# A new lead-in order, later text transposes and re-ordered last iterations in a two-layer attention kernel

**Profile.** How to read it: one execution, slowest core, us unless ns; L and a number is a source line. 1 busy time by engine, 2 the same in 40 slices (tenths; PEclk the granted TensorE clock), 3 DMA queues, 4 the chain that set the end, 5 groups by cost and what they waited for, 6 DMA issues and landing times.

```text
span 623.8 us, 14586 instructions
## 1 busy us (share of the span) xinstructions
PE 568.5 (91%) x6010; PEld 445.4 (71%) x6010; DVE 417.5 (67%) x1041; ACT 259.2 (42%) x513; POOL 242.2 (39%) x280
## 2 busy tenths in 40 slices
PE   5747998999899999999999999999999999999786
PEld 2525776787687787777767678787787787877566
DVE  5663886888589778755666657667576576573754
ACT  2223452543445354242454443544435435424242
POOL 4626345341327144234455333543543335416000
PEclk9767999999799999999999999999999999999999
DMA  8740220100000000000000000001001010010001
GB/s 298 220 156 7 69 69 3 68 9 3 1 9 10 3 2 1 1 2 2 2 1 3 2 1 31 2 1 32 2 2 31 1 32 2 1 31 2 8 27 60
DMA packets 10606, 18.82 MB, mean 30 GB/s; under 512 B 1902, under 2 KB 7966, under 8 KB 10541
## 3 DMA queue, kind: packets, MB, share of 16 engines
q1 hardware_dynamic: 9869, 17.84, 8.9%
q0 software_dynamic: 672, 0.05, 0.2%
HBM read 12.94 MB, written 3.74 MB: 27 GB/s over the span
## 4 chain that ended last, share of the span: by engine, by line
PE 81%; DVE 12%; ACT 3%; DMA 2%; issue 1%; SPq 0%; POOL 0%; ACTq 0%; DVEq 0%
PE psA L490 37%; PE psS L545 14%; PE psO L623 9%; PE psO L490 8%; PE psN L634 4%; DVE mtop L901 3%; PE psN L644 2%; PE psS L563 2%; DVE probs L893 2%; PE psA L499 2%; DMA hid<-z 1%; PE psA L579 1%; ACT q_full L755 1%; PE psA L724 1%; DMA cols<-in_cols 1%
## 5 line engine op out<-in xcount | busy, mean ns | idle before, releaser
L1167 POOL TENSOR_SCALAR q_half<-q_full,parity 128x456 f32<-128x456 f32 x64 | 91.1, 1435 | 111.6 <-ACT q_full L755 90.2
L893 DVE TENSOR_TENSOR probs<-psS,mask 114x912 f32<-114x912 f32 x64 | 67.8, 1100 | 22.0 <-PE psS L545 21.9
L901 DVE TENSOR_REDUCE mtop<-psS 114x8 f32<-114x912 f32 x64 | 67.9, 1103 | 9.8 <-PE psS L545 9.7
L775 ACT ACTIVATE probs<-psS 114x912 f32<-114x912 f32 x64 | 56.1, 929 | 21.1 <-PE psS L545 21.1
L545 PE MATMUL psS<-q_half,k_full 32*114 32x228 f32 x1024 | 64.4, 366 | 0.0
L623 PE MATMUL psO<-probs,v_ext 114*32 114x114 f32 x2048 | 64.0, 266 | 0.0
L1167 POOL TENSOR_SCALAR k_half<-k_full,parity 128x456 f32<-128x456 f32 x32 | 45.2, 1423 | 41.3 <-ACT k_full L755 41.3
L623 PEld LDWEIGHTS psO<-probs,v_ext 114*32 114x32 f32 x2048 | 48.1, 111 | 13.2 <-issue 7.8
L789 ACT ACTIVATE avT<-psO 128x456 f32<-128x456 f32 x64 | 35.2, 550 | 51.0 <-PE psO L623 50.9
L1159 POOL TENSOR_TENSOR rstd<-ve,nhalf 114x4 f32<-114x4 f32 x16 | 16.5, 1032 | 93.3 <-DVE mneg L880 83.0
L545 PEld LDWEIGHTS psS<-q_half,k_full 32*114 32x114 f32 x1024 | 46.1, 174 | 6.8 <-issue 5.6
(11 more groups left out here) (251 smaller groups left out, 1400.9 us busy)
## 6 DMA issues: line engine op xcount, KB each, us to landing
xin<-in_xin SPq DMA_DIRECT2D x9, 896.0 KB, 6.2
out<-hid SPq DMA_DIRECT2D x7, 308.0 KB
hid<-z SPq DMA_DIRECT2D x9, 128.0 KB, 2.6
out<-hid SPq DMA_DIRECT2D x7, 144.0 KB
wraw<-in_w_proj SPq DMA_DIRECT2D x2, 384.0 KB, 3.6
rows<-in_rows SPq DMA_DIRECT2D x1, 512.0 KB, 7.4
gath<-in_coeff,idx POOLq DMA_INDIRECT x20, 2.6
out<-hid SPq DMA_DIRECT2D x4, 77.0 KB
```

The source lines that it names most:

```text
L775: nc.scalar.activation(of_pair(probs[s % 2], p), pair(p), ACT.Exp).then_inc(probs_ready.of(g).sem, 1)
L893: nc.vector.tensor_tensor(of_pair(probs[s % 2], p), pair(p), mask[:].unsqueeze(1).unsqueeze(1).broadcast_to([T, 2, SLOTS, T]), ALU.mult).t ...
L901: nc.vector.tensor_reduce(mtop[s][:, 2 * p:2 * p + 2], pair(p), AX.X, ALU.max).then_inc(max_done.sem, 1)
L1167: ins = nc.gpsimd.tensor_scalar(half[tensor][g % 2][:, cc, par], full[tensor][g % 2][:, cc], parity[:, par:par + 1], None, ALU.mult)
```

**Old kernel.**

| What | Value |
|---|---|
| time, median of 3 runs | 624.86 us (624.51 to 628.1) |
| the profiled execution, its own time | 625.79 us |
| its span in the trace | 623.8 us |
| TensorE (PE) busy | 568.5 us, 91% |
| VectorE (DVE) busy | 417.5 us, 67% |
| ScalarE (ACT) busy | 259.2 us, 42% |
| GpSimd (POOL) busy | 242.2 us, 39% |
| mean granted TensorE clock | 0.968 of full speed |
| chain that ended last | PE 81%, DVE 12%, ACT 3%, DMA 2% |
| moves of an image block into `hid` | 9, median 2.6 us from issue to landing |

**Reference program.**

```python
# 36 image tokens per sample, 768 -> 256, and one class token
z = layernorm(patches, ln1_g, ln1_b) @ W_proj + b_proj
z = concat([cls, layernorm(z, ln2_g, ln2_b)]) + pos_emb
# 77 text tokens: softmax of four gathered coefficients, times four bases
t = softmax(coeff_weight[x_txt]) @ (base_embed_weight + lang_bias) * sqrt(256) + 0.1 * lang_bias[2]
h = concat([z, t], axis=1)
# first layer, 16 heads of 16: q, k = elu(x @ w) + 1, causal sums over the tokens
h = h + linear_attention(layernorm(h), wq, wk, wv, wo)
# second layer: gates from the mean token choose 2 of 8 experts for each sample
h = h + softmax_attention_with_svd_experts(layernorm(h), ...)
```

**Patch.** The iterations from -4 to -1 go; iteration 0 has a list of its own, `FIRST_ORDER`, by block and by group. In it the projection of block 2 stands ahead of group 0's inputs, and uses a bank of psS instead of the ring; blocks 3, 4 and 5, the text of groups 2 and 3 and half of group 0's q masking on VectorE stand among or after the first scores. In the steady order the text transposes (ET) stand one iteration later. SyncE moves blocks 0 and 1 into `hid` ahead of the loads of the second layer's weights, which come after block 3. In the last two iterations V, S and OV change places with neighbours, and OM issues its main products before it waits for the low-rank part.

```diff
-ITERATIONS = range(-4, 2 * NG)
...
+FIRST_ORDER = dict(
+    pe=(
+        ("EP", 0), ("PICK", 0), ("EP", 1), ("EP", 2), ("ET", 0), ("EX", 0, 0), ("EX", 0, 1), ("EX", 1, 0), ("EX", 1, 1),
+        ("XT", 0), ("QK", 0, 0), ("QK", 0, 1), ("QK", 0, 2), ("QK", 0, 3), ("V", 0, 0), ("S", 0, 0), ("V", 0, 1),
+        ("XT", 1),
+        ("AV", 0, 0), ("S", 0, 1), ("QK", 1, 0), ("TN", 0, 0), ("QK", 1, 1), ("TC", 0, 0), ("EP", 3),
+        ("AV", 0, 1), ("S", 0, 2), ("QK", 1, 2), ("TN", 0, 1), ("ET", 2), ("OUT", 0, 0), ("QK", 1, 3), ("EX", 2, 0),
+        ("TC", 0, 1), ("EX", 2, 1), ("EP", 4),
+        ("AV", 0, 2), ("S", 0, 3), ("V", 1, 0), ("TN", 0, 2), ("EX", 3, 0), ("OUT", 0, 1), ("EX", 3, 1), ("TC", 0, 2),
+        ("AV", 0, 3), ("S", 1, 0), ("V", 1, 1), ("TN", 0, 3), ("OUT", 0, 2), ("EP", 5), ("XT", 2), ("TC", 0, 3),
+    ),
...
+    dve=(
+        ("ES", 0), ("ES", 1), ("BASES", 0), ("BIAS", 0), ("EA", 0), ("TS", 0, 0), ("EA", 1), ("EZ", 0), ("EZ", 1),
+        ("TS", 0, 1), ("ES", 2), ("LN", 0), ("EA", 2), ("REST", 0), ("EZ", 2), ("XT", 0), ("LN", 1), ("QK", 0, 0),
+        ("QK", 0, 1), ("QM", 0, 1), ("QK", 0, 2), ("QK", 0, 3), ("SX", 0, 0), ("XT", 1), ("ES", 3),
+        ("SX", 0, 1), ("TN", 0, 0), ("TS", 2, 0), ("QK", 1, 0), ("QK", 1, 1), ("TS", 2, 1), ("EA", 3),
+        ("SX", 0, 2), ("TN", 0, 1), ("EZ", 3), ("OUT", 0, 0), ("QK", 1, 2), ("QK", 1, 3), ("ES", 4), ("EA", 4),
+        ("SX", 0, 3), ("TN", 0, 2), ("OUT", 0, 1), ("LN", 2), ("EZ", 4),
+        ("SX", 1, 0), ("TN", 0, 3), ("OUT", 0, 2), ("ES", 5), ("EA", 5), ("XT", 2), ("LN", 3), ("TS", 4, 0), ("TS", 4, 1),
+    ),
...
 LINEAR_ORDER = dict(
     pe=(
         ("AV", 0, 0), ("S", 0, 1), ("QK", 1, 0), ("TN", 0, 0), ("OUT", -1, 3), ("QK", 1, 1), ("TC", 0, 0),
+        ("ET", 3),
...
-        ("AV", 0, 3), ("S", 1, 0), ("V", 1, 1), ("TN", 0, 3), ("OUT", 0, 2), ("EP", 4), ("ET", 4), ("TC", 0, 3),
+        ("AV", 0, 3), ("S", 1, 0), ("V", 1, 1), ("TN", 0, 3), ("OUT", 0, 2), ("EP", 5), ("TC", 0, 3),
...
-        ("AV", 0, 2), ("S", 0, 3), ("V", 1, 0), ("TN", 0, 2), ("M", 1, 0), ("OM", -1, 2), ("TC", 0, 2), ("MT", 1, 0),
+        ("AV", 0, 2), ("S", 0, 3), ("TN", 0, 2), ("V", 1, 0), ("M", 1, 0), ("OM", -1, 2), ("TC", 0, 2), ("MT", 1, 0),
         ("M", 1, 1), ("V", 1, 1),
-        ("AV", 0, 3), ("S", 1, 0), ("MT", 1, 1), ("TN", 0, 3), ("M", 1, 2), ("OM", -1, 3), ("TC", 0, 3), ("MT", 1, 2),
+        ("S", 1, 0), ("AV", 0, 3), ("MT", 1, 1), ("TN", 0, 3), ("M", 1, 2), ("OM", -1, 3), ("TC", 0, 3), ("MT", 1, 2),
...
-        ("AV", 0, 0), ("S", 0, 1), ("OV", -1), ("MT", 0, 3), ("TN", 0, 0), ("OM", -1, 0), ("TC", 0, 0),
+        ("AV", 0, 0), ("OV", -1), ("S", 0, 1), ("MT", 0, 3), ("TN", 0, 0), ("OM", -1, 0), ("TC", 0, 0),
...
+OFF_RING = {2: ("S", 0)}
...
+                    accumulate(out_bank(g, s)[0:T, 0:D], *products, last=False)
                     xvo_ready.wait(pe, g, s)
-                    products += split_operands("uT_o", slice(None), xvo_high[:, cols], xvo_low[:, cols])
-                    accumulate(out_bank(g, s)[0:T, 0:D], *products).then_inc(produced(g).sem, 1)
...
+                    products = split_operands("uT_o", slice(None), xvo_high[:, cols], xvo_low[:, cols])
+                    accumulate(out_bank(g, s)[0:T, 0:D], *products, first=False).then_inc(produced(g).sem, 1)
+
+                def EP(blk):
+                    if blk in OFF_RING:
+                        fill(OFF_RING[blk], yt_ready, blk, 0)
+                    else:
+                        next_a(("EP", blk, 0), yt_ready, blk, 0)
...
-                    coefT_ready.wait(pe, g // 2, 1)
+                    coefT_ready.wait(pe, g // 2, g % 2)
...
+                def QM(g, cc):
+                    full_ready.wait(dve, g, cc)
+                    for par in range(2):
+                        ins = nc.vector.tensor_scalar(half[0][g % 2][:, cc, par], full[0][g % 2][:, cc],
+                                                      parity[:, par:par + 1], None, ALU.mult)
+                    ins.then_inc(qhalf_ready.sem, 1)
...
+                sp.dma_start(cols[:], A["cols"]).then_inc(cols_loaded, 16)
                 for n in range(2):
                     part = slice(n * PCH // 2, (n + 1) * PCH // 2)
                     sp.dma_start(wraw[:, part], A["w_proj"][:, part]).then_inc(w_loaded, 16)
-                sp.dma_start(cols[:], A["cols"]).then_inc(cols_loaded, 16)
...
+                load_block(2)
                 for n in "qkv":
                     sp.dma_start(plain["lw_" + n][:], A["lw_" + n]).then_inc(lin_loaded, 16)
-                load_block(2)
+                sp.wait_ge(cls_ready, 1)
+                sp.dma_start(hid[TXT:TXT + 1], cls[:, 0]).then_inc(cls_landed, 16)
+                place_block(0)
+                place_block(1)
+                for p in range(2):
+                    sp.wait_ge(z_landed[p], 16)
+                load_block(3)
+                place_block(2)
+                load_block(4)
+                sp.dma_start(plain["lw_o"][:], A["lw_o"]).then_inc(wo_loaded, 16)
+                load_block(5)
+                place_block(3)
                 mixes = 0
-                for n in ("lw_o", "mT_o", "vT_o") + tuple(f"{w}T_{n}" for n in "qkv" for w in "vm"):
+                for n in ("mT_o", "vT_o") + tuple(f"{w}T_{n}" for n in "qkv" for w in "vm"):
                     sp.dma_start(plain[n][:], A[n]).then_inc(mix_loaded, 16)
```

More of the change, by code:

```diff
@@ L50 @@
 NCOLS = 22
-MIXES, RESTS = 9, 7
+MIXES, RESTS = 8, 7
 ROWS = ("bproj", "g2", "b2", "ob")
@@ L93, in blocks_of @@
     return (0, 1) if g == 0 else (g + 1,)
-ITERATIONS = range(-4, 2 * NG)
 PAIRED = ("GA", "TS", "TE", "ET")
-LINEAR_ONLY = ("EP", "ES", "EA", "EZ", "EW", "EV", "PB", "ET", "EX", "TS", "TE", "GA", "OUT")
+BY_BLOCK = ("EP", "ES", "EA", "EZ", "EW", "EV")
+LINEAR_ONLY = ("ET", "EX", "TS", "TE", "GA", "OUT")
 MIXTURE_ONLY = ("HB", "G", "XV", "M", "MT", "MX", "KM", "OV", "OM")
+FIRST_ORDER = dict(
+    pe=(
[8 rows of a table added]
+    ),
+    act=(
[7 rows of a table added]
+    ),
+    dve=(
[7 rows of a table added]
+    ),
+    pool=(
[4 rows of a table added]
+    ),
+)
 LINEAR_ORDER = dict(
@@ L217, in steps_of @@
 def steps_of(engine):
-    for i in ITERATIONS:
+    for name, n, *args in FIRST_ORDER[engine]:
+        yield 0, name, n, args
+    for i in range(1, 2 * NG):
         for name, shift, *args in order_of(i, engine):
             g = i + shift
-            if name in PAIRED and g % 2 or name == "BS" and g:
+            if name in PAIRED and g % 2:
                 continue
-            if 0 <= g < 2 * NG and name not in (LINEAR_ONLY if is_mixture(g) else MIXTURE_ONLY):
+            if name in BY_BLOCK:
+                if g < BLOCKS:
+                    yield i, name, g, args
+            elif g < 2 * NG and name not in (LINEAR_ONLY if is_mixture(g) else MIXTURE_ONLY):
                 yield i, name, g, args
-USES_RING = dict(OS=1, OM=1, OV=1, XT=KC, QK=1, V=1, MT=1, G=1, XV=1, ET=2, EX=1)
+USES_RING = dict(OS=1, OM=1, OV=1, XT=KC, QK=1, V=1, MT=1, G=1, XV=1, ET=2, EX=1, EP=1)
+OFF_RING = {2: ("S", 0)}
 def off_ring(name, g):
-    return name == "OM" and g < LAST - 1
+    return name == "EP" and g in OFF_RING or name == "OM" and g < LAST - 1
 def ring_turns():
@@ L239, in ring_turns @@
     for _, name, g, args in steps_of("pe"):
-        for n in blocks_of(g) if name == "EP" else range(0 if off_ring(name, g) else USES_RING.get(name, 0)):
+        for n in range(0 if off_ring(name, g) else USES_RING.get(name, 0)):
             turns[(name, g, *args, n)] = turn
@@ L412, in network @@
         w_loaded, cols_loaded, rows_loaded = sem("w_loaded"), sem("cols_loaded"), sem("rows_loaded")
-        x_loaded = [sem(f"x_loaded{n}") for n in range(RING)]
+        x_loaded, wo_loaded = [sem(f"x_loaded{n}") for n in range(RING)], sem("wo_loaded")
         lin_loaded, mix_loaded, rest_loaded = sem("lin_loaded"), sem("mix_loaded"), sem("rest_loaded")
@@ L433, in ring, with block_bank @@
             return psA[turns[use]]
+        def block_bank(blk):
+            if blk in OFF_RING:
+                return psS[:, 0]
+            return ring("EP", blk, 0)
         def produced(g):
@@ L485, in split_products, with accumulate @@
                     return list(pairs) if weights_stay else [(b, a) for a, b in pairs]
-                def accumulate(ps, *products):
+                def accumulate(ps, *products, first=True, last=True):
                     for n, (lhsT, rhs) in enumerate(products):
-                        mm = nc.tensor.matmul(ps, lhsT, rhs, start=(n == 0), stop=(n == len(products) - 1))
+                        mm = nc.tensor.matmul(ps, lhsT, rhs, start=first and n == 0,
+                                              stop=last and n == len(products) - 1)
                     return mm
@@ L602, in XV @@
                         pe.wait_ge(w_lower, 6)
+                        pe.wait_ge(mix_loaded, 16 * MIXES)
                         pe.wait_ge(rest_loaded, 16 * RESTS)
@@ L669, in OUT @@
```

(137 more changed lines are left out.)

14 lines of the change are left out of this document (5 added, 9 removed), and 23 rows, old and new, of tables (act, dve, pool).

**Predicted.** TensorE, nearly always busy, was taken to set the end, after a 72 us lead-in bounded by a serial chain through DMA, VectorE and TensorE. The sum was 624.9 - 18 + 8 - 4 = 611 us, range 603 to 619 us.

**Outcome.** The edit saved 3.2% of the run time.

The kernel after takes 605.77 us (median of 4 runs, 604.57 to 605.87) against 624.72 us for the kernel before beside it. The ratio is 0.968, with a 95% interval of 0.9645 to 0.9715: faster by 3.2%, or 19 us. The profiled execution took 605.7 us, and its span is 603.5 us against 623.8 us. So the traces differ by 20.3 us, and it is this difference that they are used to explain.

The account below looks back on a forecast made before the run.

Parts of the forecast that it names:

- The lead-in: The 72 us ahead of the first weighted sums, a serial chain through DMA, VectorE and TensorE: 18 us saved.
- The move of the first blocks into `hid`: In the lead-in: issued ahead of the weight loads, it takes about 3 us instead of 8.01 us, saving 5 us.
- The q projection's start right behind its inputs: In the lead-in: group 0's q projection starts at once, without a block's projection and text transpose ahead, saving 9.3 us.
- From the q projection to the first weighted sums: In the lead-in, behind V: another block of 2.75 us leaves the path, with about 1 us of text products.
- The give-back: Iteration 0: two block projections, a text transpose and text products return, with almost no idle time free; 8 us charged.
- The end: Last iterations: swaps and earlier main products hide most exponential and low-rank time and part of the maxima waits; 4 us saved.
- The swaps: Last iterations: with earlier main products, hide most exponential and low-rank time and part of the maxima waits; 4 us in all.
- the exponentials: Last iterations: 1.76 us on the chain with TensorE idle, mostly to be hidden, within the 4 us.
- The low-rank part: Last iterations: 0.64 and 1.08 us on the chain with TensorE idle, mostly to be hidden, within the 4 us.
- The rival: VectorE stretches iteration 0 by 20 us rather than 8, no gain, about 627 us; chance 0.13 for within 1%.

**Why the prediction came out as it did.**

The prediction was 611 us, from a saving of 18 us in the lead-in, 8 us given back in iteration 0, and 4 us saved at the end. The kernel went from 624.7 to 605.8 us. The direction and the range held, but the sum lacked a term, and several terms were missed in size or cause.

**The main cause.** Two things made the kernel faster, and they weigh about the same. First, moving the text transposes one iteration on, alone, on the kernel before, gave 9.0 us (615.9 us); taking that back alone from the kernel after cost 8.9 us (614.6 us). Second, the new lead-in brings the first weighted sums from 71.98 to 49.46 us, of which 9.75 us are given back in iterations 0 and 1; without the moved transposes the lead-in's net gain was 7.4 us at the start of iteration 2. The last iteration adds 2.15 us. By stretches of the trace the measured sum is 22.5 - 9.75 + 5.4 (iterations 2 and 3) + 2.15 = 20.3 us, where the prediction had 18 - 8 + 4 = 14 us.

**The term that was missing.** The prediction counted the text transpose's stop only where it stood ahead of group 0's q projection. The same stop of TensorE stood at the ends of iterations 0 and 2, since VectorE makes the transposes' input as its last work of the iteration, and TensorE is through its own list before that. In the kernel before, TensorE waits 3.09 us there in each; one iteration later the input is long there. Iterations 2 and 3 went from 31.32 and 28.96 us to 26.83 and 28.09 us, 5.4 us that no step of the prediction held. A count of that stop over the whole span of the kernel before shows it (us in total, times, longest):

```profile
PE psA L713 <- DVE cparts L1040: 12.4, 4, 3.1
```

**The lead-in, 18 us predicted, 22.5 us measured.** Its terms:
- The move of the first blocks into `hid` was to shrink from 8.01 to 3 us, because it stood behind the weight loads. It took 4.39 us, but the cause was wrong: with those loads put ahead of it again it took 4.88 us and the kernel 605.2 us, while with block 3's 896 KB load put between the two moves it took 6.93 us and the first weighted sums came 2.9 us later. In the kernel before, that load was issued 0.5 us ahead of the move. The move also began 5.1 us earlier (22.46 against 27.57 us), which the sum did not have. The traces show two things there, which no run took apart: the projections of blocks 0 and 1 took 2.92 and 2.86 us at the full clock, not 7.13 us for both, and VectorE finished both blocks right behind their statistics, where 2.9 us of text and bias work stood between before (22.4 to 25.3 us).
- The q projection's start right behind its inputs, 9.3 us predicted: the distance from the ready inputs (44.25 us) to it was 9.4 us and is 0.1 us. The size is right. What stood there was block 3's projection (4.98 us) and the text transpose with its stop (4.3 us). No run put block 3's back alone. With the transposes alone moved in the kernel before, only 1.1 us of those 4.3 us reached the first weighted sums, as GpSimd's masked q was late and the clock then fell to half; the change also gives half of that masking to VectorE, which was not tested apart.
- From the q projection to the first weighted sums, 3.75 us predicted, it went from 18.3 to 13.7 us, 4.6 us.
- Block 2's early place, which the sum did not name, matters too: with its projection put behind group 0's inputs the first weighted sums came 7.15 us later, though the projection itself took only 3.3 us to the next start there.

**The give-back, 8 us predicted, 9.75 us measured.** It was charged to iteration 0 alone; half of it came in iteration 1. There VectorE is late, ScalarE's list stands still for 3.68 us at a step that waits for VectorE, and TensorE waits 1.52 us for the eviction behind it and then runs at half the clock for some 3 us. The order of the lists does not fix that clock: with the same lists for this iteration, three of the other kernels kept the full clock behind the same stop and had an iteration of 30.3 us, not 31.7 us. And 1.2 us are the text transpose that now stands there, as the transposes moved alone showed. Also, 8 us was near the right size by luck, only because the moved transposes took their stop away: with them back in place iterations 0 and 1 gave back 14.4 us.

**The end, 4 us predicted over two iterations, 2.15 us measured, all in the last.** The swaps in the iteration before it brought nothing (41.36 us before, 41.40 us after). TensorE still stops there for 2.5 us on VectorE's maxima, and the exponentials, which were to be hidden, still stop it: the scores waited for them before, and the transposes of the weighted sums wait for the eviction that ScalarE makes behind them after. TensorE's timeline, before and then after:

```profile
587.37 1.04 PE L545 MATMUL psS<-k_half,q_full 32*114 32x228 f32 x16 [1.25 <-ACT probs L775]
```

```profile
568.66 0.62 PE L685 MATMUL psN<-ident,avT 128*114 128x128 f32 x4 [1.21 <-ACT avT L847]
```

The low-rank part was hidden as predicted, in the last iteration: TensorE stopped there for 1.3 us on maxima and for 1.3 and 0.9 us on the low-rank part, and none of these stops is left. The product that feeds the low-rank part (OV) now runs while VectorE takes the maxima, and the output projection (OM) leaves only 3 of its 9 products for behind that part, 0.7 us less at the very end; together the last addition comes 3.3 us earlier after the first weighted sums (25.2 against 28.5 us). Of that 1.1 us went again in the final stores, from 3.0 to 4.1 us between the last addition and the end of the span; no run asked why.

**The rival** was that VectorE stretches iteration 0 by 20 us. It is busy for 30.1 of 34.8 us there, and the stretch was 4.9 us.

**What to carry to other kernels.**

When a step stops an in-order engine at the end of an iteration because another engine makes its input last, moving that step into the next iteration removes the stop at little cost: here three stops of 3.1 us fell to 0.6 us or less, iteration 1, which took one step in, grew by 1.2 us, and the kernel was 9.0 us faster. Look for the same stop at the same line all over the span, not only in the stretch that the change is about. Issue a small transfer that the chain waits for ahead of a large one on its queue, and hold the large one back until it has landed: here the two together were worth 2.5 us of the move; they were not tried apart. In a lead-in, order work by what hangs on it: block 2's projection cost 3.3 us in the later place, and its chain made the first weighted sums 7.15 us later.

**What was not expected of the hardware.**

The same stop of TensorE can be followed by a fall of the clock or not. In the kernel before it stops for 3.09 us twice, up to 101 us and up to 158.5 us. Windows of the kernel before (eighth value: the granted clock), the first stop and then the second:

```profile
98.00:100.00 2.00, 0.00 (x0) 0.00 (x0) 1.83 (x7) 0.00 (x0) 1.19 (x3) 1.00 0.00 0
100.00:102.00 2.00, 1.02 (x15) 0.84 (x19) 0.67 (x4) 0.49 (x2) 1.52 (x3) 1.00 0.00 0
...
158.00:160.00 2.00, 1.54 (x9) 1.02 (x9) 0.20 (x2) 0.71 (x2) 0.00 (x0) 0.50 0.00 0
160.00:162.00 2.00, 2.00 (x37) 1.66 (x40) 0.00 (x0) 1.99 (x6) 0.00 (x0) 0.50 0.00 0
```

After the first the clock stays at 1.00 (2.4 GHz), after the second it is 0.50 (1.2 GHz). The later stop of 1.52 us in iteration 1 was likewise followed by half the clock in the kernel after (iteration 1: 31.70 us) and with the weight loads early (31.68 us), and not with block 3's load between the moves (30.31 us), with the end as before (30.31 us) or with block 2's projection later (30.30 us). So a single stop can differ in price by more than a microsecond, here 1.4 us, with the same lists around it.
